# Expert ranks from the top-2 flags: bf16 flags straight to TensorE, and one reduction for the running count

## The edit

The flags (`chosen`) are written in bf16, into the first four rows of a buffer of five; the fifth row of the same buffer is the running count `seen`. One `tensor_reduce` over the five rows writes the next count into the fifth row of the other buffer, in place of three additions. `picks` as a sum of two flags is gone: PE multiplies with the flags themselves, the first and the second choice by a matmul each, and what tile 0 adds to the count of tile 1 comes from two more matmuls with 32 columns. The rank group has seven matmuls instead of four, and the total of each expert is taken from the last `seen`.

```diff
--- before.py
+++ after.py
@@ -218,9 +218,9 @@
         lg = sb("lg", [P, TPB, NE + 8], F32)
         lg_all = sb("lg_all", [P, NT, NE + 8], F32)
         topi = sb("topi", [P, TPB, 8], U32)
-        chosen = sb("chosen", [P, 2, TPB, TOPK, NE], F32)
-        picks = sb("picks", [P, 2, TPB, NE], BF16)
-        seen = sb("seen", [P, 2, TPB, NE], BF16)
+        picks = sb("picks", [P, 2, TPB * TOPK + 1, NE], BF16)
+        chosen = picks[:, :, 0:TPB * TOPK, :].rearrange("p v (t k) e -> p v t k e", t=TPB)
+        seen = picks[:, :, TPB * TOPK, :]
         placed = sb("placed", [P, TPB, TOPK, NE], F32)
         slot = sb("slot", [P, RR, TPB * TOPK], U32)
 
@@ -233,7 +233,6 @@
         bias_f = sb("bias_f", [NE, 2 * FF + C], F32)
         bias3 = sb("bias3", [3 * NE, C], BF16)
         sel3 = sb("sel3", [3 * NE, NE], BF16)
-        total = sb("total", [P, NE], BF16)
         count = sb("count", [P, NE], F32)
         ntile_i = sb("ntile_i", [P, NE], I16)
         ntile = sb("ntile", [P, NE], F32)
@@ -568,14 +567,18 @@
                     last.then_inc(sem("qk_out"), 1)
                 b, v = s - 5, (u - 5) % 2
                 if live(b):
-                    pe.wait_ge(sem("picks_made"), b + 1)
-                    ranks = bank[7][:, TPB * NE:2 * TPB * NE]
-                    pe.matmul(ranks, beforeb[:, :], picks[:, v].rearrange("p t e -> p (t e)"), start=True, stop=False)
-                    pe.matmul(ranks, onesb[:, :], seen[:, v].rearrange("p t e -> p (t e)"), start=False, stop=False)
+                    pe.wait_ge(sem("chosen_made"), b + 1)
+                    after(pe, sem("tallied"), b)
+                    ranks = bank[7][:, TPB * NE:2 * TPB * NE].rearrange("p (t e) -> p t e", e=NE)
                     for i, first in enumerate((region_hi, region_lo)):
-                        last = pe.matmul(ranks.rearrange("p (t e) -> p t e", e=NE), onesb[0:1, :],
-                                         first[0:1, :].rearrange("p (a e) -> p a e", a=1).to_broadcast([1, TPB, NE]),
-                                         start=False, stop=(i == 1))
+                        pe.matmul(ranks, onesb[0:1, :], first[0:1, :].rearrange("p (a e) -> p a e", a=1).to_broadcast([1, TPB, NE]),
+                                  start=(i == 0), stop=False)
+                    pe.matmul(ranks, onesb[:, :], seen[:, v, :].rearrange("p (a e) -> p a e", a=1).to_broadcast([P, TPB, NE]),
+                              start=False, stop=False)
+                    for k in range(TOPK):
+                        pe.matmul(ranks[:, 1, :], onesb[:, :], chosen[:, v, 0, k, :], start=False, stop=False)
+                    for k in range(TOPK):
+                        last = pe.matmul(ranks, beforeb[:, :], chosen[:, v, :, k, :], start=False, stop=(k == TOPK - 1))
                     last.then_inc(sem("ranked"), 1)
                 if live(s):
                     scores(s, u % 2, 2)
@@ -629,8 +632,8 @@
             steps(pe, -1, 7, 2, 4, B + 4, attend)
 
 
-            pe.wait_ge(sem("total_made"), 1)
-            pe.matmul(bank[0][:, 0:NE], onesb[:, :], total[:, :], start=True, stop=True).then_inc(sem("counted"), 1)
+            pe.wait_ge(sem("tallied"), B)
+            pe.matmul(bank[0][:, 0:NE], onesb[:, :], seen[:, B % 2, :], start=True, stop=True).then_inc(sem("counted"), 1)
             pe.wait_ge(sem("map_cols"), 1)
             for i in range(2):
                 pe.matmul(bank[1][0:1, i * P:(i + 1) * P], mapf[:, i:i + 1], ident[:, :], start=True, stop=True)
@@ -864,7 +867,6 @@
 
             push(hsh[:, 0, :], tok_f[:, HALO - 2:HALO - 2 + P + 1], 0)
             dve.memset(xs[:, :, :, :], 1.0)
-            dve.memset(seen[:, :, :, :], 0.0)
             take_ids(0)
             push(hsh[:, 1, :], hsh[:, 0, :], 1)
             dve.memset(veo_mem[:, :, :], 0.0)
@@ -1107,14 +1109,9 @@
                 if live(b):
                     dve.wait_ge(sem("chosen_made"), b + 1)
                     after(dve, sem("ranked"), b)
-                    dve.tensor_tensor(seen[:, v, 0, :], seen[:, 1 - v, 1, :], picks[:, 1 - v, 1, :], ALU.add)
-                    dve.tensor_tensor(picks[:, v], chosen[:, v, :, 0, :], chosen[:, v, :, 1, :], ALU.add)\
-                        .then_inc(sem("picked"), 1)
-                b, v = s - 4, (u - 4) % 2
-                if live(b):
-                    dve.wait_ge(sem("picked"), b + 1)
-                    dve.tensor_tensor(seen[:, v, 1, :], seen[:, v, 0, :], picks[:, v, 0, :], ALU.add)\
-                        .then_inc(sem("picks_made"), 1)
+                    with nc.allow_low_precision(reason="a count of at most 64 tokens"):
+                        dve.tensor_reduce(seen[:, 1 - v, :], picks[:, v].rearrange("p k e -> p e k"), AX, ALU.add)\
+                            .then_inc(sem("tallied"), 1)
 
             attend(-1, 3)
             dve.wait_ge(sem("wv_turned"), 1)
@@ -1124,9 +1121,6 @@
             steps(dve, 0, 7, 2, 4, B + 4, attend)
 
 
-            v = (B - 1) % 2
-            chain(dve.tensor_tensor(total[:, :], seen[:, v, 1, :], picks[:, v, 1, :], ALU.add))
-            dve.sem_inc(sem("total_made"), 1)
             dve.wait_ge(sem("counted"), 1)
             chain(dve.tensor_copy(count[:, :], bank[0][:, 0:NE]))
```

## The computation

```python
h = _L0_tok_ref(x, ...)                      # n-gram embeddings, 16 x 256 tokens, 128 channels
h = h + _L0_attn_ref(_layernorm(h), ...)     # spiking attention, 8 heads
h = h + _L0_ffn_ref(_layernorm(h), ...)      # 32 experts, the best 2 of each token
...
    probs = jax.nn.softmax(x @ Wgate + bgate, axis=-1)
    router_w, sel = jax.lax.top_k(probs, K)                                  # K = 2, E = 32
    comb = (jax.nn.one_hot(sel, E, dtype=x.dtype) * router_w[..., None]).sum(axis=1)
    def body(acc, xs):                                                       # for each expert
        h = jax.nn.silu(x @ Wg_e + bg_e) * (x @ Wu_e + bu_e)
        acc = acc + w_e[:, None] * (h @ Wd_e + bd_e)
```

## Where the time went without the edit

| | |
|---|---|
| time, median of 3 runs | 458.8 us (456.73 to 513.89) |
| the profiled execution | 458.41 us, span 456.6 us, mean granted clock 0.859 |
| busy over the span | PE 75%, DVE 63%, POOL 56%, ACT 54% |
| steady attention steps, 220.00 to 240.00 us | PE 19.49, DVE 19.66, ACT 18.52, POOL 14.09 us busy of 20.00; clock 1.00 |
| the tail of that stage, 240.00 to 260.00 us | PE 14.19, DVE 14.65, ACT 9.45, POOL 15.27 us busy of 20.00; clock 0.64 |
| the chain that ended last | PE 41%, POOL 23%, issue 19%, DVE 8% |

### One profiled run, no edit

The page is one execution under the profiler, slowest core; times in us unless marked ns, Lnnn a source line. Parts: engine busy times, 40 slices in busy tenths (PEclk is TensorE's granted clock), DMA queues, the critical chain, the costliest instruction groups (busy, mean ns, idle before and its releaser), DMA issues.

```text
span 456.6 us, 12025 instructions
## 1 busy us (share of the span) xinstructions
PE 341.5 (75%) x2918; PEld 288.2 (63%) x2937; DVE 288.3 (63%) x1270; ACT 247.3 (54%) x613; POOL 254.1 (56%) x298
## 2 busy tenths in 40 slices
PE   2264646474769899999999356999999999999700
PEld 1164636363644456666666226999999999999600
DVE  6833333323344779999997734767777677777547
ACT  0132222212141889999995233777777777777443
POOL 5777777777700002666667770666666566666600
PEclk9986675666698999999997566999999999999955
DMA  2166454545565000111111112333332232211078
GB/s 75 52 186 193 128 185 124 186 141 174 152 197 114 1 1 8 44 50 44 47 41 52 51 53 50 87 94 87 79 79 83 76 81 79 76 42 24 2 285 267
DMA packets 49898, 43.29 MB, mean 95 GB/s; under 512 B 7606, under 2 KB 45250, under 8 KB 49870
## 3 DMA queue, kind: packets, MB, share of 16 engines
q1 hardware_dynamic: 41710, 28.13, 21.6%
q0 software_dynamic: 8160, 14.84, 10.8%
HBM read 30.15 MB, written 14.81 MB: 98 GB/s over the span
## 4 chain that ended last, share of the span: by engine, by line
PE 41%; POOL 23%; issue 19%; DVE 8%; DMA 4%; ACT 2%; POOLq 1%; SPq 1%; DVEq 0%; ACTq 0%
POOL grams_mem L379 12%; PE bank L654 11%; POOL results L416 7%; PE bank L668 6%; PE bank L535 4%; POOL regions L407 3%; PE bank L591 3%; PE bank L566 2%; DMA grams_mem<-in_L_tok_emb,ids 2%; PE bank L612 2%; DVE h_all L1211 2%; PE bank L547 2%; PE bank L624 2%; PE bank L588 1%; PE bank L677 1%
## 5 line engine op out<-in xcount | busy, mean ns | idle before, releaser
L416 POOL DMA_INDIRECT results<-row_mem,pair_i x95 | 93.3, 982 | 68.2 <-issue 51.4
L379 POOL DMA_INDIRECT grams_mem<-in_L_tok_emb,ids x96 | 90.9, 947 | 33.4 <-issue 27.7
L654 PE MATMUL bank<-row_mem,att_mem 128*128 128x128 f32 x760 | 102.5, 279 | 0.0
L654 PEld LDWEIGHTS bank<-row_mem,att_mem 128*128 128x128 f32 x760 | 94.4, 195 | 0.1
L805 ACT ACTIVATE gramsT_mem<-bank,att_mem 128x128 f32<-128x128 f32 x190 | 59.5, 364 | 51.1 <-PE bank L654 51.1
L1180 DVE SCALAR_TENSOR_TENSOR gramsT_mem<-bank,att_mem,gramsT_mem 128x128 f32<-128x128 f32 x190 | 57.9, 346 | 42.6 <-ACT gramsT_mem L805 40.4
L407 POOL DMA_INDIRECT regions<-row_mem,slot x64 | 62.8, 981 | 26.8 <-issue 17.0
L668 PE MATMUL bank<-wd,gramsT_mem 128*128 x380 | 63.6, 290 | 0.0
L813 ACT ACTIVATE att_mem<-wgu_mem 128x516 f32 x95 | 60.0, 632 | 0.5 <-issue 0.4
L464 PE MATMUL bank<-ident,grams_mem 128*128 128x128 f32 x96 | 22.1, 394 | 45.5 <-DMA grams_mem<-in_L_tok_emb,ids 45.3
L668 PEld LDWEIGHTS bank<-wd,gramsT_mem 128*128 128x128 f32 x380 | 50.0, 192 | 1.5
(11 more groups left out here) (237 smaller groups left out, 582.8 us busy)
## 6 DMA issues: line engine op xcount, KB each, us to landing
grams_mem<-regions SPq DMA_DIRECT2D x95, 66.0 KB, 1.8
wgu_mem<-in_L_ffn_Wg SPq DMA_DIRECT2D x16, 256.0 KB
wgu_mem<-in_L_ffn_Wu SPq DMA_DIRECT2D x16, 256.0 KB
wd<-in_L_ffn_Wd SPq DMA_DIRECT2D x16, 256.0 KB
wgu_mem<-results SPq DMA_DIRECT2D x8, 512.0 KB, 6.5
regions<-pad_row SPq DMA_DIRECT2D x1, 2112.0 KB, 12.4
out_h<-h_all SPq DMA_DIRECT2D x8, 256.0 KB, 5.0
grams_mem<-in_L_tok_emb,ids POOLq DMA_INDIRECT x96
```

Of the source, the lines that this page charges most:

```text
L379: pool.indirect_dma_start(grams[:, u, t, n, :], None, emb[n], bass.IndirectOffsetOnAxis(ap=ids[:, b * TPB + t, n:n + 1], axis=0))\
L416: pool.indirect_dma_start(results, bass.IndirectOffsetOnAxis(ap=pair_i[:, u, :], axis=0), yy[:, u % YR, :], None, bounds_check=NPAIR - 1, ...
L654: last = pe.matmul(bank[u % 2][:, c * P:(c + 1) * P], wr[:, u % WR, c * P:(c + 1) * P], xgT[:, u % 2, :], start=True, stop=True)
```

## Forecast, written ahead of the run

The prediction took a loop through PE and ACT in the attention stage, without DVE, as the bound: 458.4 us plus 1.6 us (11 steps of 0.15 us) gave 460.0 us, range 456.6 to 462.4.

## Timing with the edit

Change in run time: +0.74%.

The changed kernel takes 462.85 us (median of 13 runs, 460.65 to 464.08); the kernel before took 458.8 us beside it (13 runs). The ratio is 1.0074, with a 95% interval of 1.0045 to 1.0104: 3.4 us slower (2.1 to 4.8). The two medians as they stand lie 4.05 us apart, inside that interval. Three runs of the kernel before, one of these 13 and two of the 23 beside the last experiments, stood above 510 us, in a slower state, and are left out of the ratios. The profiled execution took 463.44 us, with a span of 461.6 us and a mean clock of 0.861, against 456.6 us and 0.859.

What follows compares the result with a forecast made beforehand.

Steps and rivals of the forecast that it cites:

- the loop that sets the step: Attention stage: router matmuls, PE's queue, output projection, ACT, router again, without DVE; from 6.19 to about 6.34 us a step.
- The price of the three added matmuls: PE's rank group, inside the loop: growing from four matmuls to seven was to add 0.15 us a step.
- The step that failed: PE's rank group: growth from four matmuls to seven was priced at 0.15 us, with no term for their order.
- The total: Eleven steps with both attention and ranks: stage ends 11 x 0.15 = 1.6 us later, giving 460.0 us.
- DVE's saving: DVE, each attention step: 539 ns of operations go, a reduction of 310 ns comes; about 0.2 us saved off the loop.
- The counter-case: DVE, at 98%, really paces the attention step: 11 steps of 0.18 us less give 456.5 us; no chance of its own.
- The way to the end: Behind attention: POOL's unbroken queue of row sends starts 1.6 us later, delays the experts and hides the shorter final count.

Runs made afterwards that it cites:

- the last experiments: One-row matmuls of the rank group moved last in the changed kernel, 459.27 us; moved first in the kernel before, 461.96 us; each against 458.93 us.

## Looking back

### Why the prediction had the direction and half of the size

The main cause: the change put the two one-row matmuls of the rank group at its head. Between the q and k projections and the score matmuls, on the loop that sets the step, PE then passes three times instead of once between weights of 128 rows and weights of 1 or 32 rows. With that order alone turned round in the kernel before, its step went from 6.183 to 6.397 us and its time up by 0.54% (0.24 to 0.84%); with it turned back in the changed kernel, the step fell from 6.477 to 6.261 us, and the time lay 0.18% above the kernel before (an interval of -0.06 to 0.41%) instead of 0.74%. The three matmuls that were added give the rest: put alone into the kernel before, they made the step 6.263 us. The two parts, 0.214 and 0.080 us, add up to the 0.294 us measured in each steady step.

- **What sets the step: right.** The prediction read a loop from PE's router matmuls through PE's queue to the last matmul of the projection of the attention's output, then through ACT back to the router, and held that DVE is not on it, though DVE was busy 98% of the time. All of the lost time showed up as ACT's wait for the projection, 0.83 us after against 0.54 us. DVE was busy 18.79 of 20.00 us after. The changed kernel with the one-row matmuls back at the end kept all of DVE's new work and a wait of 0.26 us a step, and its step was 0.216 us shorter.
- **The price of the three added matmuls: nearly twice what they cost.** The prediction divided the 0.19 us from the first to the fourth matmul of the old group by three, 0.063 us each, and took 0.15 us for three more, two of them narrower. They cost 0.080 us. Of those 0.19 us, 0.13 lay between the count (starting at 233.06 us) and the first one-row matmul (233.19), and the other two starts followed within 0.02 and 0.04 us. A gap that occurs once in the group was spread over three matmuls.
- **The step that failed: the order was not priced.** The prediction put the order of the group at nothing and counted only matmuls and their columns. The diff moves the one-row matmuls from the end of the group, where 32-row score matmuls follow without a gap, to its head. That adds two passages, 0.214 us a step or 0.107 us each. Not all of the 0.214 us need be gaps. With the one-row matmuls last, the first score matmul starts at 233.20 us, between the two of them (233.19 and 233.23), and how much this overlap is worth was not separated.
- **The total: the direction was right, the size half.** The prediction had 11 x 0.15, which is 1.65 and which it wrote as 1.6 us. The steps were longer by 3.0 us in all (ten by 0.29 and the eleventh by 0.03), and by the ratio of the runs the kernel lost 3.4 us (2.1 to 4.8). The forecast was 460.0 us, up to 462.4. The median of 462.85 us lies just above that, while 458.8 x 1.0074 = 462.2 us lies inside. By luck two errors partly cancelled in each step: the matmuls were priced 0.07 us too high and the order 0.21 us too low.
- **DVE's saving: smaller than reckoned, and worth nothing either way.** Three additions of 144, 220 and 175 ns went, 539 ns; the reduction took 392 ns where 310 were estimated. The 147 ns left are off the loop. The counter-case used 0.18 us a step, though 539 less 310 ns is 0.23 us.
- **The way to the end: right in the main.** The prediction had the delay passed through POOL's queue of row sends to the experts. POOL's last row send starts at 276.84 us instead of 272.02, of which 2.66 us are the late start of the stage, and the tiles behind it take 184.6 and 184.8 us. Up to that send, though, 0.8 us of the 3.0 us that the steps lost was made up (2.66 + 3.0 against 4.82 us), in a stretch where the clock differed too. The queue was also not as unbroken as before: the chain that ended last lay on the sends from 249.56 us in the kernel before, and only from 266.52 us in the changed one, where the ranks of the last block come ahead of them.
- **A wait that the prediction had not named.** The added wait in PE's queue was tried and costs nothing: with one more wait in the kernel before the step stayed at 6.183 us, with one fewer in the changed kernel at 6.477 us.

The strongest counter-case of the prediction, DVE as the pacing engine and 456.5 us, is refuted: DVE's work fell by 147 ns a step and the step grew.

The Trainium skill states a rule that would explain the gap (TensorEngine Tiling (Array Packing), section Key Properties): changing the tiling mode, not merely the tile, drains TensorE. The runs agree, if matmuls of one and three rows count as the 32-row mode. The gap is there between 128 rows and 1, and between 128 and 32. It is not there between 1 and 32 rows (233.19 to 233.20 us before), nor between 3 and 32 (230.77 to 230.78 us before). The page gives no price; here it was 0.107 us each. That the gap is such a drain was not seen directly; shown is that it comes and goes with the order of row counts.

What stays open: the start of the attention stage moved between 153.36 and 159.05 us among the profiles, together with the clock granted from 140 to 146 us (1.00 in the earliest; 0.50 in the four latest, among them the changed kernel and the kernel before with one more wait). Which of the two causes the other is not shown, nor whether the change makes a late start likelier; 156.60 us, against 157.16 us in the changed kernel, occurred with the rank group of before. What the clock gave back in the tail of the stage, where it was 0.50 before and 1.00 after from 248 to 256 us, was not separated either.

### What to carry to other kernels

Group TensorE's matmuls by the rows of their weights: put a bias or offset matmul of a few rows next to others of few rows, here in front of the 32-row score matmuls, and not between full ones. The kernel has such matmuls left, as the last section shows; moving them was not tried. When a group of matmuls is priced from a timeline, take each start against the one before it, not the mean, since one of the distances may hold a gap that depends on the neighbours. An engine busy for 98% can still be off the loop: follow who waits for whom through one whole step before counting what is saved on it.

### What the runs showed of the hardware

- A passage between weights of 128 rows and of 1 or 32 rows cost PE about 0.107 us at the granted clock of 1.00 (half of the 0.214 us that two more of them made); three bf16 matmuls of 32, 32 and 64 columns with full weights cost 0.080 us together.
- The same gap stands at the bias matmuls of 3 rows, which lie between full ones in every step before and after. Full matmuls of 128 columns start about (0.34 - 0.22) / 2 = 0.06 us apart; from the 3-row one to the full one behind it 0.16 us pass. In front of 32-row matmuls the gap is missing. Before:

```profile
230.77 0.22 PE L626 MATMUL bank<-bv,onesb 3*128 3x128 bf16 x1
230.78 0.43 PE L535 MATMUL bank<-gramsT_mem,kT 32*128 32x256 bf16 x4
...
233.57 0.34 PE L588 MATMUL bank<-prT,oT 128*128 128x128 bf16 x3
233.84 0.22 PE L590 MATMUL bank<-bp,onesb 3*128 3x128 bf16 x1
234.00 0.49 PE L591 MATMUL bank<-h_all,ident 128*128 x2
```

- A second semaphore wait that has long been met, at a matmul behind others in PE's queue, costs nothing measurable (6.183 us a step with and without).
- The reduction over five rows of bf16, read with a distance of 32 elements (64 bytes), took 392 ns for 160 elements; the one over contiguous f32 took 274 ns for 128 in the same profile. No gain from the smaller type is seen, but the two differ in length, distance and group as well. The Trainium skill (VectorE: DVE Perf Modes, The perf-mode tier table) lists tensor_reduce as 1x for every type, which the two figures do not contradict; how much of the 392 ns comes from the distance was not measured.
